# Cross attention and a mixture of experts on one core: routing per batch, scattered notes, two early tiles of expert 0

## The chip, the cores and the metric

The kernel runs on one core of a Trainium2 chip. The metric is the device time in microseconds (us) of one execution. Before the change it was 859.76 us, the median of three runs (859.4 to 862.01).

## The reference

The input x has 4 batches of 512 rows of 512 numbers, in float32. With LN(x) = (x - mean)/sqrt(var + 1e-5) over the last axis, the reference does two things one after the other:

```
# 1: cross attention, per batch b; ctx is 4 x 512 x 512, mask marks valid context rows
scores = LN(x) @ ctx.T / sqrt(512);  scores = where(mask, scores, -1e30)
x = x + softmax(scores) @ ctx            # zero where a batch has no valid row
# 2: mixture of experts over all 2048 rows, 8 experts, top 2
n = LN(x);  logits = n @ router.T        # 2048 x 8
top 2 of the logits; gates = softmax over these two values
h = n @ w_in[e].T  (2048 wide, halves a and b);  y_e = (silu(a) * b) @ w_out[e].T
x = x + sum over the two experts of gate * y_e + bias
```

With the inputs that the reference draws, evaluating its router gives the experts 557, 582, 342, 411, 801, 614, 495 and 294 rows. In tiles of 128 rows that is 5, 5, 3, 4, 7, 5, 4 and 3 tiles, 36 in all. Batches 0 and 1 give expert 0 together 277 rows.

## The kernel before

Every large product is done in three passes of TensorE matmuls (high times high, high times low, low times high part), so each operand is split: ScalarE (ACT) writes the high part, and VectorE (DVE) or GpSimd (POOL) subtracts it from the original to get the low part. Each engine executes one hand-written queue of instructions, in the order in which the code issues them; semaphores order the engines among each other. SyncE (SP) issues the large DMAs, POOL the indirect ones.

Stage 1, attention, goes over 16 tiles of 128 rows (n = 4b + j). In slot n, PE turns (transposes) the normalised rows of tile n+1, computes the scores of tile n, turns the probabilities of tile n-1 and does the readout of tile n-2. DVE in the same slot does the low part of the rows (`rows_lo`, L931), the scaling of LN1 for tile n+2 (`normalise`, L925), the row maximum (L947), the low part of the probabilities (L953), and the residual with the statistics of LN2 (L964 to L971). ACT does the high parts, the exponential (L706), and LN2's scaling (`normalise2`, L720). In slot 3 of a batch PE also turns the LN2 rows of the batch before and multiplies them with the router (`logits`, L541). POOL adds the bias to the rows (L360) and stores them as the base of the output.

Stage 2, routing, starts when the logits of all 16 tiles are there. DVE runs a sequence of small dependent instructions over tables of 16 tiles by 8 experts (L1069 to L1155): the two best experts of each row, gates, and counts; PE sums ranks and counts with matmuls (L598 to L600); one-hot tables for the slot of each row and matmuls over them (L606) give each slot its token and gate; last the plan (which tile has which expert) is written and `plan_ready` raised. Then the first rows are gathered by index (POOL, L412).

Stage 3 is a loop over tiles of 128 slots. Here PE does in `tile(t)`: `up` of chunk 1 (12 matmuls, L626), turn of chunk 0's product (L484), `up` 2, turn 1, `down` 0 (6 matmuls, L644), turn of the next rows, `up` 3, turn 2, `down` 1 and 2, turn 3, `up` 0 of tile t+1, `down` 3. For every chunk ACT computes silu (L826) and the high part of the turned product (L831), DVE the product (L1176) and the low part (L1180). DVE ends a tile with `product(t+1, 0)`, then `y_out` (L1188: the result in PSUM times the gate, into SBUF), then `win_lo(3)`; `tile(t+1)` starts on it with `product(t+1, 1)`. POOL adds the result to the output by an indirect DMA (L458). Where the next tile has another expert, ACT splits its weights (L756) and DVE (`win_lo`, L1162) and POOL (`wout_lo`, L396) do the low parts, behind the work of the tile. Where it has the same expert, each of the three runs a tiny copy (L811, L1166, L407) that only raises the semaphores. The loop body is under an `If` on a flag, and the flags are read from SBUF into a register by `value_load`: one on PE (whether the tile is live), two on DVE (live, and whether the expert changes).

## Time and profile before

| what | value |
|---|---|
| median of the runs | 859.76 us |
| span of the profiled execution | 860.2 us |
| PE busy | 802.8 us, 93% of the span |
| mean granted clock of PE | 0.968 of full speed |
| attention, to the last logits | to 158.3 us |
| routing, to the first `up` | 158.3 to 201.6 us |
| 36 tiles and one more `up` | 201.6 to 847.0 us |

The profile is of one execution, whose span from first to last instruction is 860.2 us; the page shows nothing of it outside that span, and the span is 0.4 us over the median. PE's clock is granted at one of two levels, 1.2 GHz (0.5) or 2.4 GHz (1.0).

### The profile page before, as it was taken

Reading aid. Unit: us, or ns where it says so; the run is one execution under the profiler, and the core shown is the slowest. Engines: PE = TensorE matmul, PEld = TensorE weight load, DVE = VectorE, ACT = ScalarE, POOL = GpSimd, SP = SyncE. Lnnn points to the kernel's source line nnn. Section 1 sums busy time; section 2 is a strip of 40 time slices with the busy share of each in tenths; the row PEclk is TensorE's granted clock in tenths of the full one; section 3 lists DMA queues with packets and bytes.
Section 4 is the critical chain, followed back from the end, with each engine's and each line's share of the span. In section 5 each row is a group of like instructions: output and inputs, shape, how many; then the busy total and the mean of one; then the engine's idle time right before and its main releaser. Section 6 shows DMA issues by size and latency. Waiting matters only on the chain.

```text
span 860.2 us, 17726 instructions
## 1 busy us (share of the span) xinstructions
PE 802.8 (93%) x3892; PEld 659.5 (77%) x3893; DVE 396.0 (46%) x826; ACT 318.6 (37%) x780; POOL 323.7 (38%) x371
## 2 busy tenths in 40 slices
PE   5899999349999999999999999999999999999993
PEld 5778788248888888888888888888888888888882
DVE  4786774995222723263452272222362227226321
ACT  3555647203222622262352262222352226226321
POOL 4335253724112551246272254112173126414621
PEclk9999999759999999999999999999999999999997
DMA  8523453403611281119145128111136122811211
GB/s 279 182 90 131 156 214 123 171 0 106 250 24 24 72 286 32 24 24 329 24 178 176 26 85 279 24 24 28 33 134 219 24 32 92 267 24 24 36 25 24
DMA packets 28512, 92.48 MB, mean 108 GB/s; under 512 B 3344, under 2 KB 3344, under 8 KB 24400
## 3 DMA queue, kind: packets, MB, share of 16 engines
q1 hardware_dynamic: 19104, 68.44, 21.6%
q0 software_dynamic: 9392, 23.86, 13.1%
q8 instruction: 6, 0.10, 0.0%
q14 instruction: 10, 0.08, 0.0%
HBM read 262.95 MB, written 18.09 MB: 327 GB/s over the span
## 4 chain that ended last, share of the span: by engine, by line
PE 85%; DVE 6%; issue 2%; POOL 1%; ACT 0%; DVEq 0%; ACTq 0%; POOLq 0%
PE bank L626 46%; PE bank L644 23%; PE bank L484 7%; PE bank L526 4%; PE bank L509 3%; PE bank L541 1%; DVE work L1070 1%; POOL wout L422 1%; DVE bn L890 0%; DVE resid L964 0%; PE bank L606 0%; DVE bn L968 0%; DVE probs L1152 0%; DVE rows L925 0%; DVE wout L1113 0%
## 5 line engine op out<-in xcount | busy, mean ns | idle before, releaser
L626 PE MATMUL bank<-win,rowsT 128*128 128x512 f32 x1740 | 430.4, 397 | 0.9 <-DVE rowsT L1170 0.9
L626 PEld LDWEIGHTS bank<-win,rowsT 128*128 128x128 f32 x1740 | 318.5, 188 | 64.2 <-DVE rowsT L1170 1.1
L644 PE MATMUL bank<-wout,gT 128*128 128x512 f32 x864 | 222.4, 399 | 0.0
L1176 DVE TENSOR_TENSOR work<-bank,work 128x256 f32<-128x256 f32 x145 | 61.3, 423 | 282.4 <-ACT work L826 277.3
L644 PEld LDWEIGHTS bank<-wout,gT 128*128 128x128 f32 x864 | 154.1, 188 | 33.1 <-DVE gT L1180 6.0
L826 ACT ACTIVATE work<-bank 128x256 f32<-128x256 f32 x145 | 56.0, 386 | 321.1 <-PE bank L626 321.1
L407 POOL COPY sink_pool<-ones 128x1 f32<-128x1 f32 x119 | 21.9, 188 | 284.7 <-ACT sink_act L811 280.8
L396 POOL TENSOR_TENSOR wout<-raw_out,wout 128x1024 fp32r<-128x1024 f32 x30 | 94.0, 3150 | 33.3 <-ACT wout L756 28.4
L1180 DVE TENSOR_TENSOR gT<-bank,gT 128x256 fp32r<-128x256 f32 x144 | 60.0, 417 | 60.4 <-ACT gT L831 60.4
L1162 DVE TENSOR_TENSOR win<-raw_in,win 128x2048 fp32r<-128x2048 f32 x28 | 72.7, 2596 | 22.7 <-ACT win L756 22.7
L831 ACT ACTIVATE gT<-bank 128x256 fp32r<-128x256 f32 x144 | 54.9, 381 | 71.5 <-PE bank L484 71.5
L458 POOL DMA_INDIRECT out<-probs,idx_to x36 | 57.4, 1595 | 55.1 <-DVE probs L1188 48.8
L352 POOL TENSOR_TENSOR win<-raw_in,win 128x512 f32 (+1 forms) x30 | 39.3, 1336 | 62.6 <-ACT win L685 62.5
L756 ACT ACTIVATE win<-raw_in 128x2048 fp32r<-128x2048 f32 x32 | 61.3, 1916 | 3.0 <-issue 3.0
L484 PE MATMUL bank<-ident,work 128*128 128x128 f32 x288 | 54.7, 271 | 0.0
L484 PEld LDWEIGHTS bank<-ident,work 128*128 128x128 f32 x288 | 40.0, 139 | 18.8
L412 POOL DMA_INDIRECT rows<-xn_rows,idx x38 | 38.3, 1009 | 33.1 <-POOL idx L447 30.8
L526 PE MATMUL bank<-win,wout 128*128 128x512 f32 (+1 forms) x192 | 49.7, 409 | 0.1
L811 ACT COPY sink_act<-ones 128x1 f32<-128x1 f32 x239 | 38.8, 190 | 26.3 <-issue 23.6
L509 PE MATMUL bank<-win,rowsT 128*128 128x512 f32 (+1 forms) x192 | 47.6, 397 | 0.0
L484 PE MATMUL bank<-ident,rows 128*128 128x128 f32 x220 | 33.9, 277 | 9.7 <-DVE rows L925 4.6
L509 PEld LDWEIGHTS bank<-win,rowsT 128*128 128x128 f32 x192 | 36.9, 192 | 7.8
(149 smaller groups left out, 632.2 us busy)
## 6 DMA issues: line engine op xcount, KB each, us to landing
raw_in<-w_in SPq DMA_DIRECT2D x152, 1024.0 KB
raw_out<-w_out SPq DMA_DIRECT2D x152, 512.0 KB
raw_in<-ctx_cols SPq DMA_DIRECT2D x4, 1024.0 KB, 5.4
raw_in<-ctx_rows SPq DMA_DIRECT2D x4, 1024.0 KB, 6.3
out<-resid POOLq DMA_DIRECT2D x4, 1024.0 KB, 5.1
xn_rows<-raw_out SPq DMA_DIRECT2D x14, 256.0 KB, 2.1
resid<-x SPq DMA_DIRECT2D x1, 2048.0 KB, 11.5
resid<-x SPq DMA_DIRECT2D x2, 512.0 KB, 3.8
```

What stands on the lines that cost most here:

```text
L396: return pool.tensor_tensor(wout[:, LO, c, :], raw_out[:, c, :], wout[:, HI, c, :], ALU.subtract)
L458: pool.indirect_dma_start(out, bass.IndirectOffsetOnAxis(idx_to[:], 0), probs[:, 0, :], None, compute_op=ALU.add).then_inc(y_added, 16)
L484: mm = pe.transpose(dst[:, k * P:(k + 1) * P], src[:, k * P:(k + 1) * P], ident[:])
L509: mm = pe.matmul(b_scores[j % 2][:], rowsT[j % 2][:, s, k, :], ctx_part(par, 0, v, k), start=False, stop=(m == 3 * KD))
L526: mm = pe.matmul(b_read[:], probsT[j % 2][:, s, k, :], ctx_part(par, 1, v, k), start=(m == 0), stop=(m == 3 * KM - 1))
L626: mm = pe.matmul(b_h[c][:], rowsT[0][:, s, k, :], win[:, v, c, k * CF:(k + 1) * CF], start=(m == 0), stop=(m == 3 * KD - 1))
L644: mm = pe.matmul(b_y[:], gT[c % 2][:, s, k, :], wout[:, v, c, k * D:(k + 1) * D], start=(c == 0 and m == 0), stop=(c == CHUNKS - 1 and m = ...
L756: return act.activation(dst[:, HI, c, :], raw[:, c, :], ACT.Copy)
L826: act.activation(silus[c % 2], b_h[c][:, 0:CG], ACT.Silu).then_inc(silu_done, 1)
L1162: dve.tensor_tensor(win[:, LO, c, :], raw_in[:, c, :], win[:, HI, c, :], ALU.subtract).then_inc(win_ready[c], 1)
L1176: dve.tensor_tensor(gated[c % 2], b_h[c][:, CG:CF], silus[c % 2], ALU.mult).then_inc(g_done, 1)
L1180: dve.tensor_tensor(gT[c % 2][:, LO, :, :].rearrange("p k q -> p (k q)"), b_gT[c % 2][:, 0:CG], gT[c % 2][:, HI, :, :].rearrange("p k q -> ...
```

## The change

Routing is done for one batch at a time. Two batches late, DVE does the top-2 and counts of batch b-2 at the end of slot 0 of batch b (`route_first`, `route_second`, `route_count`) and the gates and places at the end of slot 1 (`route_gates`, `route_slots`). For each of the 8 (tile, choice) pairs of a batch POOL scatters a note of three words (token, gate, target row) to its place in a table in DRAM. Expert e has a fixed region of 18 tiles of places there, so that a place needs only the rank, and not the counts of later batches. The table is read back by one DMA. The one-hot tables and their 32 matmuls go. The loops over batches are unrolled.

The first 256 rows of expert 0 from batches 0 and 1 are the two "lead" tiles. Tile 0 is written out by hand on every engine, woven into the routing of batches 2 and 3; tile 1 waits for the plan. The weights of expert 0 are split earlier, two on ACT between slots 14 and 15.

In the loop, the tiny copies go (`If` without `Else`), and semaphores count experts, not tiles. PE reads three values a tile from SBUF (live, expert of t, expert of t+1), DVE four (live, next expert, change flag, and in `y_out` the place). The bias is no longer added by POOL in attention: `y_out` adds it to the result before the gate multiplies (the two gates of a row sum to 1). `y_out` is now two instructions and stands behind `win_lo(3)`. LN1's scaling stays on DVE. SP stores the base rows.

```diff
+            def y_out(t, lead=False):
+                dve.wait_ge(y_part, 4 * t + CHUNKS + 2)
+                dve.tensor_tensor(probs[:, 0, :], b_y[:], bias_bc, ALU.add).then_inc(y_copied, 1)
+                dve.wait_ge(y_added, 16 * t + 16)
+                dve.wait_ge(y_copied, t + 2)
+                gate = lead_notes_f[:, t, GATE:GATE + 1] if lead else notes_f[:, bass.ds(place_at_tile(dve, t), 1), GATE]
+                dve.tensor_scalar(probs[:, 1, :], probs[:, 0, :], gate, None, ALU.mult).then_inc(y_scaled, 1)
             def tile(t, lead=False):
-                next_changed = dve.snap(dve.value_load(plan[0:1, 1, bass.ds(t + 1, 1)], min_val=0, max_val=1))
+                next_e = expert_at_tile(dve, t + 1)
+                next_changed = flag_at_tile(dve, CHANGED, t + 1)
...
                 product(t + 1, 0)
-                y_out(t)
-                win_lo(3, t + 2, next_changed)
+                win_lo(3, next_e, next_changed)
+                y_out(t, lead)
...
+                if b >= 2:                      # in slot(b, j) on DVE
+                    if j == 0:
+                        route_first(b - 2); route_second(b - 2); route_count(b - 2)
+                    if j == 1:
+                        route_gates(b - 2); route_slots(b - 2)
...
+            first_win_lo(0)                     # DVE behind slot 15
+            route_first(B - 2)
+            probs_lo(TT - 1)
+            route_second(B - 2)
...
+            x_lo(0)
+            root_out(B + 1, EARLY)
+            residual(TT - 2)
+            route_count(B - 2)
+            residual(TT - 1)
...
+            product(0, 2)
+            route_first(B - 1)
+            g_lo(0, 1)
+            route_second(B - 1)
+            route_count(B - 1)
+            product(0, 3)
+            route_gates(B - 1)
+            route_slots(B - 1)
+            g_lo(0, 2)
+            first_wout_lo(2)
+            x_lo(1)
+            g_lo(0, 3)
+            first_wout_lo(3)
+            plan_runs()
+            product(1, 0)
...
+            y_out(0, lead=True)
+            plan_tiles()
+            plan_out()
```

(`route_first` is a copy out of PSUM and 6 more instructions, `route_second` 6, `route_count` 2 or 3, `route_gates` 3, `route_slots` 8 or 9, `plan_runs` 8, `plan_tiles` 5, `plan_out` 8; those of routing work on 8 experts by 4 tiles, 32 numbers a partition.)

## Rows read from the trace of the kernel before

**Rows 1.** The page: span and the chain that ended last, by engine.

```profile
span 860.2 us, 17726 instructions
PE 85%; DVE 6%; issue 2%; POOL 1%; ACT 0%; DVEq 0%; ACTq 0%; POOLq 0%
```

**Rows 2.** Stages: stretch, length, busy of PE, PEld, DVE, ACT, POOL, clock, DMA.

```profile
158.30:201.60 43.30, 15.60 (x80) 14.99 (x81) 39.02 (x63) 7.34 (x13) 22.99 (x12) 0.57 0.23 79
201.60:847.00 645.40, 645.40 (x3036) 525.24 (x3036) 246.22 (x508) 222.62 (x617) 231.95 (x290) 1.00 0.33 98
```

**Rows 3.** DVE in order of time, routing: start, length, line, operation, [idle before].

```profile
162.46 8.91 DVE L1070 TENSOR_TENSOR work<-work,rows 128x128 f32<-128x128 f32 x1
...
177.36 0.18 DVE L1104 CAST slots_i<-slots 128x32 int32<-128x32 f32 x1
177.58 0.18 DVE L1105 TENSOR_SCALAR places_i<-slots_i 128x32 int32<-128x32 int32 x1
...
190.49 0.49 DVE L1132 SCALAR_TENSOR_TENSOR rows<-rows 1x336 f32<-1x336 f32 x1
...
199.03 0.14 DVE L1155 CAST in_use<-rows 1x1 int32<-1x1 f32 x1
```

**Rows 4.** DVE in slots 8 to 10 of attention.

```profile
84.65 1.29 DVE L890 BATCH_NORM_STATS2 bn<-resid 128x6 f32 x2
...
92.88 1.24 DVE L900 TENSOR_SCALAR ve<-mvs 128x8 f32<-128x8 f32 x1
...
96.06 0.55 DVE L925 TENSOR_SCALAR rows<-resid,mvs,rstd 128x512 f32 x1 [0.24 <-DVE shift L917]
```

**Rows 5.** PE in the same slots, turning the rows of tile 12.

```profile
96.73 0.65 PE L484 MATMUL bank<-ident,rows 128*128 128x128 f32 x4 [1.05 <-DVE rows L925]
```

**Rows 6.** ACT in slot 15: the copies for the router.

```profile
133.12 1.08 ACT L727 ACTIVATE raw_out<-bank 128x512 f32<-128x512 f32 x2 [2.04 <-PE bank L484]
```

**Rows 7.** POOL's gather by index: count, shortest, median and longest, ns.

```profile
L412 POOL DMA_INDIRECT rows<-xn_rows,idx x38: 982/1006/1070, 195.0 to 837.9; - x38
```

**Rows 8.** PE around the change to another expert at 436.5 us.

```profile
436.52 2.89 PE L626 MATMUL bank<-win,rowsT 128*128 128x512 f32 x12
...
442.36 1.63 PE L644 MATMUL bank<-wout,gT 128*128 128x512 f32 x6
...
454.34 2.89 PE L626 MATMUL bank<-win,rowsT 128*128 128x512 f32 x12
```

**Rows 9.** DVE at the same change.

```profile
437.38 0.74 DVE L1188 TENSOR_SCALAR probs<-bank,gate_of 128x512 f32<-128x512 f32 x1
438.04 3.52 DVE L1162 TENSOR_TENSOR win<-raw_in,win 128x2048 fp32r<-128x2048 f32 x1
441.48 0.41 DVE L1176 TENSOR_TENSOR work<-bank,work 128x256 f32<-128x256 f32 x1
441.81 0.41 DVE L1180 TENSOR_TENSOR gT<-bank,gT 128x256 fp32r<-128x256 f32 x1
```

**Rows 10.** POOL at the same change: three low parts in a row.

```profile
435.83 10.34 POOL L396 TENSOR_TENSOR wout<-raw_out,wout 128x1024 fp32r<-128x1024 f32 x3 [4.06 <-ACT wout L756]
```

**Rows 11.** The line `win_lo` on DVE: four a change.

```profile
L1162 DVE TENSOR_TENSOR win<-raw_in,win x28: 2281/2292/3520, 281.9 to 794.9; 128x2048 fp32r<-128x2048 f32 x28
```

**Rows 12.** DVE across the loop's end, one tile later.

```profile
456.57 0.75 DVE L1188 TENSOR_SCALAR probs<-bank,gate_of 128x512 f32<-128x512 f32 x1 [2.48 <-DMA out<-probs,idx_to]
...
459.06 0.42 DVE L1176 TENSOR_TENSOR work<-bank,work 128x256 f32<-128x256 f32 x1 [1.67 <-issue]
```

**Rows 13.** ACT across one load of a flag and its `If`.

```profile
421.95 0.38 ACT L831 ACTIVATE gT<-bank 128x256 fp32r<-128x256 f32 x1
422.76 1.92 ACT L756 ACTIVATE win<-raw_in 128x2048 fp32r<-128x2048 f32 x1 [0.43 <-issue]
```

**Rows 14.** A plain tile: `y_out`, next product; PE's turn that needs it.

```profile
829.51 0.75 DVE L1188 TENSOR_SCALAR probs<-bank,gate_of 128x512 f32<-128x512 f32 x1 [0.74 <-PE bank L644]
...
834.70 0.38 PE L484 MATMUL bank<-ident,work 128*128 128x128 f32 x2
```

More of the change, by code:

```diff
@@ L380, in _ @@
                 ctx_lo(1, 0, k)
-            pool.wait_ge(bias_in, 16)
-            batch(0, first=True)
-            with pool.Fori(1, B - 1) as b:
-                batch(b)
-            batch(B - 1, last=True)
-            base_out(B - 1)
-            pool.wait_ge(read_done, TT + 2)
-            for c in range(CHUNKS // 2, CHUNKS):
-                pool.wait_ge(win_hi[c], 1)
-                pool.tensor_tensor(win[:, LO, c, :], raw_in[:, c, :], win[:, HI, c, :], ALU.subtract).then_inc(win_ready[c], 1)
@@ new lines, in splits @@
+            def splits(t):
+                next_e = expert_at_tile(pool, t + 1)
+                next_changed = flag_at_tile(pool, CHANGED, t + 1)
+                for c in range(CHUNKS - 1):
+                    wout_lo(c, next_e, next_changed)
+            pool.wait_ge(plan_ready, 1)
+            pool.wait_ge(notes_in, 16)
+            for b in range(2, B):
+                pool.wait_ge(xn_stored[b], 32)
+            next_rows(2)
+            for b in range(B):
+                pool.wait_ge(out_based[b], 16)
@@ L463, in _ @@
+            add_y(0, lead=True)
+            next_rows(3)
+            splits(1)
+            add_y(1, lead=True)
+            with pool.Fori(LEAD, LEAD + SLOT_TILES) as t:
+                live = flag_at_tile(pool, LIVE, t)
                 with pool.If(live != 0):
-                    tile(t)
-            used = pool.snap(pool.value_load(in_use[0:1, 0:1], min_val=1, max_val=SLOT_TILES))
-            pool.wait_ge(gathered, 16 * used + 32)
+                    wout_lo(CHUNKS - 1, expert_at_tile(pool, t), flag_at_tile(pool, CHANGED, t))
+                    next_rows(t + 2)
+                    splits(t)
+                    add_y(t)
@@ L555, in slot @@
                     rows2_turn(b - 1, 1)
-                if not (first and j == 0):
-                    probs_turn(n - 1, j - 1)
+                if n:
+                    probs_turn(n - 1)
                 if second:
@@ L561, in slot @@
                     logits(b - 1, 1)
-                if not (first and j < 2):
-                    read(n - 2, b - 1 if j < 2 else b, j - 2)
+                if n >= 2:
+                    read(n - 2)
                 if second:
@@ L791, in _ @@
-            normalise2(B - 1, 3, tail=True)
-            rows2_copy(B - 1, 2)
-            rows2_copy(B - 1, 3)
+            for n in range(TT):
+                slot(n // TB, n % TB)
+                if n == TT - 2:
+                    first_win_hi(0)
+                    first_win_hi(1)
+            first_win_hi(2)
             first_win_hi(3)
-            act.wait_ge(gate_exp, 1)
-            act.activation(gate_out[:], gate_in[:], ACT.Exp).then_inc(gate_exp, 1)
-            def split(kind, c, r, flag, used=None):
+            act.wait_ge(scores_done, TT + 2)
@@ L1126, in _ @@
-            ends_1 = ends[0:1, :].unsqueeze(1).to_broadcast((1, SLOTS_T, E))
-            le = small_plan[0:1, :].rearrange("p (t e) -> p t e", e=E)
-            tile_no = lane_ids[0:1, 0:SLOTS_T]
-            expert, run_end, expert_next, run_start, other = (plan_f[:, i, :] for i in range(5))
-            step(dve.tensor_tensor(le, ends_1, tile_no.unsqueeze(2).to_broadcast((1, SLOTS_T, E)), ALU.is_le))
-            step(dve.tensor_reduce(expert, le[:, :, 0:E - 1], AX, ALU.add))
-            step(dve.scalar_tensor_tensor(out=le, in0=le, scalar=float(P), in1=ends_1, op0=ALU.mult, op1=ALU.add))
@@ L1206, in _ @@
-            win_lo(0, 1, changed)
-            x_lo(0)
-            win_lo(1, 1, changed)
-            for c in range(CHUNKS // 2, CHUNKS):
-                dve.wait_ge(wout_hi[c], 1)
-                dve.tensor_tensor(wout[:, LO, c, :], raw_out[:, c, :], wout[:, HI, c, :], ALU.subtract).then_inc(wout_ready[c], 1)
-            for c in (2, 3):
-                win_lo(c, 1, changed)
-            product(0, 0)
-            with dve.Fori(0, SLOT_TILES) as t:
-                live = dve.snap(dve.value_load(plan[0:1, 3, bass.ds(t, 1)], min_val=0, max_val=1))
+                win_lo(3, next_e, next_changed)
```

1124 lines of the change are left out of this document (602 added, 522 removed).

## The prediction, made before the changed kernel ran

> **What bounds the kernel now.** I read the page's chain of waits first: PE holds 85% of the span of 860.2 us, DVE 6% [rows 1]. Then the busy time by stage. In the 645.4 us of the expert loop PE is busy all of the time, at full clock; in the 43.3 us of routing it is busy for 15.6, most of it warming matmuls and one-hot sums, at a mean clock of 0.57, while DVE is busy for 39.0 [rows 2]. So two things count: how much of the routing stage goes under PE work, and whether PE stays unbroken in the loop. Third I read the loop instruction by instruction. A tile is 454.34 - 436.52 = 17.82 us [rows 8], the same with and without a change of expert. So the splits of the weights are hidden before. How narrowly is to be seen at the change: DVE's product for chunk 1 starts at 441.48 and its low part at 441.81, ending at 442.22; `down` 0, which needs that low part, starts at 442.36 on PE [rows 8, 9]. The cover is 0.14 us.
>
> The sum is made on the profiled span. The median is 0.4 us below it; I take that off at the end.
>
> **Routing and the lead tiles: what is won.** One instruction on 32 numbers a partition takes 0.18 us and the next starts 0.22 us after it [rows 3]. Batch 0's routing is 15 such at the end of slot 8 and 11 at the end of slot 9, 26 x 0.22 = 5.7 us. DVE is the bound just there: from 84.65 it works without a gap until LN1's scaling of tile 12 at 96.06, and PE has already waited 1.05 us for that [rows 4, 5]. So the 5.7 us go onto the path, less about 1.0 if L900, which took 1.24 for what else takes 0.2, isn't held up again: 4.7 us. Bounds: 0, if PE's other work took its place, to 6.
>
> Batch 1's routing (28 instructions, 6.2 us) falls into slots 12 and 13, where DVE has no statistics of a next batch to do. It comes out 4.3 us late at the row maximum of slot 14. Behind it ACT now has two weight splits of 1.92 us [rows 13] ahead of the router copies, for which it had 2.04 us to spare before [rows 6]. 4.3 + 3.8, less 2.0 and some 0.9 of PE's own queue, is 5.2 us. Bounds 2 to 7.
>
> From there I laid the new queues side by side by durations of the rows. PE has 21.3 us of work from the third batch's last logits to the fourth's (readouts, turns, three `up`, logits) and waits about 5 (1.9 for ACT, whose splits stand ahead of the last probabilities, 2.7 for LN2's chain of small steps). In the old clock of the trace the last logits so end at 173.0 instead of 158.3, but with three quarters of tile 0's `up` done. Behind them the end of the stage is a chain on DVE: `route_first` to `route_slots` of batch 3, 28 instructions, 6.2; a wait for silu 3 and its tables 1.9; low parts of tile 0 with two weight halves and the next rows, 5.0; `plan_runs` 2.0; product and `y_out` 1.9; `plan_tiles` with four wide operations (one such of 336 numbers is 0.49) 2.1, `plan_out` 1.7 [rows 3]. 173.0 + 20.8 = 193.8. With the 4.7 us of batch 2 the plan is there at 198.5, the old one at 199.2 [rows 3]. Now tile 0 is wholly done by then, and tile 1's first `up` too. Old loop body 0 started at 204.4, new body 1 starts about 1 us after the plan, 199.5 to 202. Gain: 17.8 + about 4 = 22 us.
>
> POOL must keep up: 32 scatters at the gather's 1.0 us each [rows 7] (nearest row; 1.6 if they cost what the add into the output does). 8 x 1.0 for batch 2 stand before `wout_lo(1)`, which PE needs for `down` 1 of tile 0: just in time at 1.0, some 4 us late at 1.6, of which 2 would show. DVE's 8.91 us instruction in the old stage, which takes 0.3 elsewhere, ran while POOL split weights [rows 3]; such a collision costs the new chain 0 to 5 more. And PE's gaps may cost it clock again. I take 2 us for all of these (0 to 8). Gain 20, bounds 12 to 27.
>
> **The loop: what is paid.** The plain tile first. `y_out`'s second instruction needs the first one's end (829.5 + 0.7), a load of the place, then itself; then comes the loop's end. From `y_out`'s start to the next product it took 459.06 - 456.57 = 2.5 us with two loads, when only issuing was in the way [rows 12]. A load and its `If` take up to 422.76 - 421.95 = 0.8 us; I take 0.45 for the load alone (bounds 0.2 and 0.8) [rows 13]. 830.2 + 0.1 + 0.45 + 2.5 + 0.4 (three loads instead of two, one `Else` less) = 833.6, and PE's turn is at 834.70 [rows 14]. Product 0.35: hidden with some 0.7 to spare. At 0.8 a load it is gone.
>
> At a change there is nothing to spare. `win_lo(3)` could start 0.66 earlier with `y_out` out of its way, but it is held in any case (3.52 us against a median of 2.29), so I let it end at 441.5 as before [rows 9, 11]. Before, `y_out` ran ahead of it (437.38) and its issue cost was hidden under its 3.5 us [rows 9]. Now it stands behind it:
> - add of the bias, PSUM to SBUF, 0.7: to 442.2
> - its semaphore 0.1 and the load of the place 0.45: 442.75
> - from there to the product, by the 2.5 above, +0.45 for a third load, -0.4 for the `Else`: 445.3
> - product and low part until PE can go, 0.75: 446.05, where PE now starts `down` 0 at 442.36 [rows 8].
>
> That is 3.7 us a change. There are 28/4 = 7 changes, all in the loop, before and after (tile counts are the same, 36: the lead takes 256 of expert 0's 557 rows and leaves 3 tiles) [rows 11]. 7 x 3.7 = 26 us. The floor, with loop and loads free: 0.7 + 0.1 + 0.5 + 0.75 - 0.35 of old distance = 1.7 a change, 12 us (7 if `win_lo(3)` also ends 0.66 earlier). The ceiling: the gate instruction is SBUF to SBUF, and POOL is inside its three low parts until 446.17 [rows 10]; if it waits for all of them, it ends at 446.7 and PE goes at 447.5, 5.1 a change, 36 us. `win_lo(3)` itself shows such a hold [rows 11].
>
> A rule of the Trainium skill bears on that ceiling ("SBUF — State Buffer", section "SBUF: two separate sides"): GpSimd and VectorE share a port pair as an exclusive lock for a whole instruction, for VectorE operations in a two-port mode or with two SBUF inputs. By that rule the gate instruction waits at least for the POOL instruction under way, to about 443.9, which is still earlier than the issue of the product at 445.3, so it would add nothing unless POOL's next one also goes first.
>
> The tiny copies that go were all beside PE's work: 0. PE's two more loads: it had shown no gap at the loop's end with one; two more are 0.9 us of its issue. A bubble, if any, would come 34 times; I take 0, bound 0.3 each, 10 us. The Trainium skill ("TensorE: Matmul & The Clock Gate", "Architectural detail: the array is 16× 32×32, not 1× 128×128") gives TensorE a queue of 64 instructions; by it the sequencer can be that far ahead and the bubble is 0.
>
> The end: `y_out` of the last tile lies open, two instructions and a load instead of one, +1 us.
>
> Sum: 860.2 - 20 + 26 + 1 = 867.2, less 0.4: 867 us.
>
> **The rivals.**
> 1. Routing wins and the loop holds (other side). Mechanism: DVE's issue between `win_lo(3)` and `product(t+1, 1)`. It decides from a product start of 442.0 us in the old clock, 0.5 later than before; at that nothing is paid. For it: PE was never held there. Against it: two instructions of 0.7 and 0.5 that depend on each other already exceed it. Time 860 - 22 + 1 = 839; with only the floor of 12, 851. So "faster" spans 839 to 857.
> 2. POOL's port makes the stall 5.1 a change and PE, or the plain tile on DVE, gets a bubble at every loop end: 860 - 18 + 36 + 1 = 879 without the bubble, up to 889 with it. For it: the 3.52 us row. Against it: DVE got its turn between two of POOL's.
> 3. Routing in attention buys nothing, since DVE is full there: gain 12, stalls 12: 861, no change. That the change doesn't do what it says I leave out: the plan chain is clearly shorter.
>
> **How the numbers follow.** Forecast (stall 3 to 4.3 a change, gain 16 to 24): 0.47, own range 860 to 875. Rival 2: 0.14. Rival 1: 0.15 at the floor, 0.13 with none. Rival 3: 0.11. A difference of 0.3% is 2.6 us, about what a measurement of this kernel can tell from none. Faster by more than that 0.30, within 0.09, slower 0.61. The range of 8 in 10 leaves out the fastest tenth (below 844) and the slowest (above 883).
>
> **What would show it.** In the trace after: PE idle before `down` 0 or the turn of chunk 1 seven times, released by DVE, 3 to 4 us each; plain tiles still 17.8. DVE's product behind `y_out` with "issue" before it. The plan within 2 us of 199, tile 0 done by then. PE waiting 4 to 6 us in slots 9 to 11 for DVE. The forecast is wrong if tiles with a change stay at 17.8 (then 839), or if the loop's body 1 starts after 210.

## The result, and the profile after

| | before | after |
|---|---|---|
| median of the runs, us | 860.49 (859.40 to 862.01) | 906.08 (905.29 to 906.98) |
| ratio, 95% interval | | 1.0521 [1.0499, 1.0543] |
| span of the profiled execution, us | 860.2 | 904.6 |
| PE busy, us | 802.8 | 820.1 |
| mean granted clock of PE | 0.968 | 0.957 |
| first `up` of tile 1's body | 222.3 | 209.9 |
| from one tile to the next, same expert | 17.84 | 17.97 |
| added by one change of expert | 0 | 6.7 |
| start of the last write to the end of the span | 11.3 | 14.2 |

The kernel is slower, as forecast, but by 45.6 us and not by 7, outside the range. Interval by interval (PE's turn of the next rows marks each tile), the profiled executions differ so: the loop starts 12.4 us earlier; 7 changes x 6.7 add 46.9; the 34 intervals, each about 0.13 longer, add 4.3; the end adds 4.2, 1.3 before the last write and 2.9 behind it; tile 1's first `up`, in part at half the clock, adds 1.4. -12.4 + 46.9 + 4.3 + 4.2 + 1.4 = 44.4, which is the difference of the spans.

The longest of what PE waited for in the kernel after, over the whole span (releaser; us in total, times, longest):

```profile
PE bank L495 <- DVE work L1162: 28.4, 7, 4.1
PE bank L535 <- DVE resid L982: 7.3, 1, 7.3
PE bank L616 <- DVE in_use L1094: 6.7, 1, 6.7
PE bank L495 <- DVE rows L943: 6.2, 4, 3.8
PE bank L500 <- DVE bn L913: 5.8, 1, 5.8
PE bank L554 <- ACT work L744: 3.7, 4, 3.0
PE bank L634 <- DVE gT L1166: 3.5, 7, 0.5
```

The seven waits for DVE's product in the first line are new. None of them is in the kernel before, where the product was in time by 0.14 us [rows 8, 9]. One change, DVE in order of time (start, length, line, operation, idle before it):

```profile
439.34 2.29 DVE L1134 TENSOR_TENSOR win<-raw_in,win 128x2048 fp32r<-128x2048 f32 x1 [1.61 <-ACT win L752]
441.55 0.42 DVE L1162 TENSOR_TENSOR work<-bank,work 128x256 f32<-128x256 f32 x1
442.36 3.71 DVE L1134 TENSOR_TENSOR win<-raw_in,win 128x2048 fp32r<-128x2048 f32 x1 [0.39 <-ACT win L752]
445.99 0.68 DVE L1172 TENSOR_TENSOR probs<-bank,resid 128x512 f32<-128x512 f32 x1
447.66 0.91 DVE L1178 TENSOR_SCALAR probs<-probs,notes_sb 128x512 f32<-128x512 f32 x1 [0.99 <-DVE probs L1172]
450.37 0.42 DVE L1162 TENSOR_TENSOR work<-bank,work 128x256 f32<-128x256 f32 x1 [1.80 <-issue]
```

These rows answer [rows 9]. `product(t+1, 0)` starts at 441.55 and `product(t+1, 1)` at 450.37, 8.8 us apart; before, the same two stood 441.48 - 437.04 = 4.4 apart. Between them are the split (3.71), the two steps of `y_out` with 0.99 between them, and 1.80 of issue before the product. POOL's split holds the gate step here for 0.4 us (0.91 for 0.49), and that costs nothing: from the start of the gate step to the product it is 450.37 - 447.66 = 2.71 us, and at a tile with no change, where nothing holds it, 251.76 - 249.05 = 2.71 as well:

```profile
249.05 0.49 DVE L1178 TENSOR_SCALAR probs<-probs,notes_sb 128x512 f32<-128x512 f32 x1 [1.00 <-DVE probs L1172]
251.76 0.42 DVE L1162 TENSOR_TENSOR work<-bank,work 128x256 f32<-128x256 f32 x1 [2.23 <-issue]
```

PE at the same change:

```profile
450.85 0.44 PE L495 MATMUL bank<-ident,work 128*128 128x128 f32 x2 [4.04 <-DVE work L1162]
451.18 2.47 PE L634 MATMUL bank<-wout,gT 128*128 128x512 f32 x6
453.44 1.06 PE L495 MATMUL bank<-ident,rows 128*128 128x128 f32 x4
454.15 3.45 PE L616 MATMUL bank<-win,rowsT 128*128 128x512 f32 x12
```

PE waits 4.04 us. And then the six matmuls of `down` 0 take 2.47 us, where they take 1.63 in [rows 8], and the twelve of `up` 3.45 for 2.89. By stretch (length, PE busy, granted clock, DMA share, GB/s):

```profile
444.00:447.00 3.00, 2.81 (x13) 1.00 0.49 147
447.00:450.50 3.50, 0.00 (x0) 1.00 1.08 360
450.50:453.00 2.50, 2.15 (x7) 0.75 0.81 329
453.00:456.00 3.00, 3.00 (x12) 0.64 1.00 381
456.00:459.00 3.00, 3.00 (x16) 1.00 1.00 312
```

The clock was at 1.0 up to the wait, PE did nothing from 447.0 to 450.5, and when it goes on part of its time is granted at the lower level: 2.5 x 0.25 + 3 x 0.36 = 1.7 us of full-speed work lost. Wait 4.05, clock 1.7 and a wait of 0.5 for the low part of a turned product (the `gT` line above) make 6.3 of the 6.7 us. That 0.5 us goes back to ACT in the tile before the new expert's:

```profile
427.05 1.91 ACT L752 ACTIVATE win<-raw_in 128x2048 fp32r<-128x2048 f32 x1 [1.18 <-issue]
```

ACT's first split starts 1.18 us behind the instruction before it, as its own two register loads stand between them (0.43 with one before, [rows 13]). DVE's first `win_lo` needs that split, and what stands behind it comes later with it. The kernel e9 below shows that the loads are the cause: with them elsewhere the wait is all but gone.

### The profile page after: what moved, and what is told of

It is laid out like the page before. It is cut to its first block, busy times and chain, and to the rows that moved or that the text cites. A ratio compares the mean times of both kernels' runs of the same rounds, so it can differ in the third digit from the quotient of the medians.

```text
span 904.6 us, 16505 instructions
## 1 busy us (share of the span) xinstructions
PE 820.1 (91%) x3824; PEld 660.4 (73%) x3825; DVE 396.5 (44%) x821; ACT 292.8 (32%) x545; POOL 305.7 (34%) x270
## 4 chain that ended last, share of the span: by engine, by line
PE 68%; DVE 10%; issue 9%; ACT 5%; DVEq 2%; ACTq 1%; DMA 1%; POOL 1%; SPq 0%; POOLq 0%
PE bank L616 34%; PE bank L634 20%; PE bank L495 6%; PE bank L535 4%; PE bank L518 3%; ACT win L752 3%; DVE win L1134 2%; PE bank L554 1%; DMA raw_in<-ctx_cols 1%; DVEq L235 1%; DVE work L1162 1%; DVE probs L1172 1%; DVE gT L1166 1%; DVEq L232 1%; DVE resid L982 1%
## 5 line engine op out<-in xcount | busy, mean ns | idle before, releaser
L616 PE MATMUL bank<-win,rowsT 128*128 128x512 f32 x1740 | 439.8, 402 | 6.7 <-DVE in_use L1094 6.7
L634 PE MATMUL bank<-wout,gT 128*128 128x512 f32 x864 | 233.6, 412 | 6.1 <-DVE gT L1166 3.5
L634 PEld LDWEIGHTS bank<-wout,gT 128*128 128x128 f32 x864 | 159.1, 194 | 43.7 <-DVE gT L1166 10.9
L453 POOL DMA_INDIRECT out<-probs,both_idx x36 | 57.8, 1605 | 258.4 <-DVE probs L1178 250.9
L1134 DVE TENSOR_TENSOR win<-raw_in,win 128x2048 fp32r<-128x2048 f32 x31 | 83.2, 2685 | 24.9 <-ACT win L752 24.9
L407 POOL DMA_INDIRECT rows<-xn_rows,both_idx x36 | 45.9, 1275 | 52.1 <-PE bank L495 39.8
L356 POOL TENSOR_TENSOR win<-raw_in,win 128x512 fp32r<-128x512 f32 x30 | 39.6, 1344 | 66.2 <-ACT win L701 66.1
L535 PE MATMUL bank<-win,wout 128*128 128x512 f32 x192 | 52.1, 424 | 7.3 <-DVE resid L982 7.3
L518 PE MATMUL bank<-win,rowsT 128*128 128x512 f32 x192 | 51.1, 419 | 0.0
L535 PEld LDWEIGHTS bank<-win,wout 128*128 128x128 f32 x192 | 37.7, 203 | 15.4 <-issue 7.5
L364 POOL DMA_INDIRECT notes<-to_note,places_i x32 | 32.3, 1010 | 27.1 <-DVE places_i L1053 18.4
```

The costliest lines, as they stand in the source:

```text
L453: pool.indirect_dma_start(out, bass.IndirectOffsetOnAxis(idx_to, 0), probs[:, 1, :], None, compute_op=ALU.add).then_inc(y_added, 16)
L518: mm = pe.matmul(b_scores[j % 2][:], rowsT[j % 2][:, s, k, :], ctx_part(b % 2, 0, v, k), start=False, stop=(m == 3 * KD))
L535: mm = pe.matmul(b_read[:], probsT[j % 2][:, s, k, :], ctx_part(b % 2, 1, v, k), start=(m == 0), stop=(m == 3 * KM - 1))
L616: mm = pe.matmul(b_h[c][:], rowsT[0][:, s, k, :], win[:, v, c, k * CF:(k + 1) * CF], start=(m == 0), stop=(m == 3 * KD - 1))
L634: mm = pe.matmul(b_y[:], gT[c % 2][:, s, k, :], wout[:, v, c, k * D:(k + 1) * D], start=(c == 0 and m == 0), stop=(c == CHUNKS - 1 and m = ...
L1134: return dve.tensor_tensor(win[:, LO, c, :], raw_in[:, c, :], win[:, HI, c, :], ALU.subtract)
```

## The experiments

Each was timed beside the kernel before, and every ratio is to that. "A change costs" is what the intervals of the profile are longer than plain ones, summed and divided by 7. "Distance" is from the start of `product(t+1, 0)` to the start of `product(t+1, 1)` on DVE at a change.

**e1: the kernel before, with the order of after.**

```diff
                 product(t + 1, 0)
-                y_out(t)
                 win_lo(3, t + 2, next_changed)
+                y_out(t)
```

> The kernel before with one edit: win_lo(3) ahead of y_out in DVE's tile. Theory A (what stands behind win_lo(3) on DVE is open at a change of expert, and PE's gap then costs clock too): y_out (0.75) now starts at about 441.5 in the old clock, the next product is issued 2.5 us after it, at 444.0 instead of 441.5, so PE waits about 2.3 us at each of 7 changes, and if the granted clock then falls for a few us another 1.5 each: 16 to 27 us slower, 876 to 887. Theory B (the loss at a change in the changed kernel comes from its weights arriving or being split late, or from its more numerous loads of flags): nothing of that is in this kernel, so 860 as before, within 2 us.

Measured: 866.72 us, ratio 1.0061 [1.0038, 1.0085]. A change costs 0.67 us, PE waits 0.2 for the product, and no clock is lost. Neither theory held: the order by itself is a small part. DVE's loads of flags show why. Here, and in the kernel after (of three loads behind the gate step two are of this line):

```profile
L1218 DVEq TENSOR_LOAD <-plan x1: 306/306/306, 293.5 to 293.5; - x1
L235 DVEq TENSOR_LOAD <-plan x2: 305/306/307, 448.1 to 449.6; - x2
```

In e1 `win_lo(3)` runs from 292.38 to 296.07, and the loads of the next body are done under it, at 293.5 and 294.3; `y_out` (0.74) then has the product right behind it, 0.66 us after its start. In the kernel after the queue of DVE stands at the gate step's wait for the add, to 446.7, so the loads come only behind `win_lo(3)` and lie open. So it is the order together with the wait between the two steps that puts the issue into the path. (The order of after with a one-step `y_out` wasn't run in the kernel after.)

**e2: the kernel after, with the order of before.**

```diff
-                win_lo(3, next_e, next_changed)
                 y_out(t, lead)
+                win_lo(3, next_e, next_changed)
```

> The changed kernel with y_out ahead of win_lo(3) again, all else as in it. Theory A: add, gate and the loop's issue run under the 2.3 to 3.5 us of win_lo(3); of the 4.0 us that PE waits at a change at most 1 remains, the clock stays at 2.4 GHz, and a change costs 0 to 1.5 us more than a plain tile instead of 6.8: 37 to 47 us off, 860 to 869. Theory B: win_lo(3) now comes later, so a change costs as much as now or more: 906 or above.

Measured: 887.75 us, ratio 1.0292 [1.0249, 1.0335]; PE waits 2.2 us a change, which costs 4.4. Neither theory: 18 us go, and most of the stall stays.

**e3: the kernel after, with its register loads moved to where the engines idle.**

```diff
             def tile(t, lead=False):                       # DVE
-                next_e = ...; next_changed = ...            # now behind product(t, 1) and g_lo(t, 0)
                 x_lo(t + 1)
+                place = place_at_tile(dve, t)               # was in y_out
...
-                up(t + 1, 0, next_e)                        # PE
+                up(t + 1, 0, expert_at_tile(pe, t + 1))     # was loaded at the loop's top
```

> The changed kernel with y_out still behind win_lo(3), but the loads of next expert and change flag on DVE moved behind the first product of the tile, the load of the place moved ahead of the last low part, and PE's load of the next expert moved from the loop's top to just ahead of the last up. Theory A: of DVE's chain at a change the 0.99 us between add and gate shrinks by the load (0.3 to 0.5), and the 2.7 us from gate to product by two loads (0.6 to 1.0): 0.9 to 1.5 us a change, 6 to 10 us, and the 0.13 us a tile that plain tiles are longer than before go too if they are PE's issue at the loop's top: 4 us. Together 10 to 14 us off, 892 to 896. Theory B with loads as the main cost: most of the 52 us that the loop is longer would go, 860 to 870. Theory B with late weights: no change, 906.

Measured: 885.87 us, ratio 1.0280 [1.0241, 1.0319]; a change costs 4.4 us, PE waits 2.3. That is more than the theory's 892 to 896 allowed. Plain intervals are back at 17.85 us, and the 0.13 us sit where PE's load was: from `up` 1, the first work behind the loop's top, to the next turn it is 2.85 us in the kernel after and 2.73 here and before. Two loads at the loop's top, as PE has here, cost nothing; three cost 0.13. At a change no issue is left before the product, but the gate step is now held:

```profile
442.58 1.64 DVE L1178 TENSOR_SCALAR probs<-probs,notes_sb 128x512 f32<-128x512 f32 x1 [0.26 <-DVE probs L1172]
```

It takes 1.64 us for 0.49, beside POOL's low parts. The hold that was hidden under the issue in the kernel after comes out when the issue goes.

**e4: `residual(14)` ahead of the routing of batch 2.** PE's longest wait, 7.26 us, is for this step of DVE: the readout of tile 15 needs the bank that `residual(14)` reads, and in the new order `route_second`, `x_lo(0)` and `root_out` stand ahead of it.

```diff
             probs_lo(TT - 1)
+            residual(TT - 2)
             route_second(B - 2)
...
             root_out(B + 1, EARLY)
-            residual(TT - 2)
```

> The changed kernel with one instruction group moved: the residual of tile 14 on DVE directly behind the low part of tile 15's probabilities, ahead of the second choice of batch 2, the low part of the first gathered rows and LN2's root chain. Theory: the readout of tile 15, which waits 7.3 us for that residual (both use one bank), starts about 4 us earlier, and the half clock behind that gap goes with it; what then ends last is LN2's chain, 1 to 2 us later than now. 3 to 7 us off, 899 to 903. Rival: the lead part is bound by the DVE chain to the plan in any case, so nothing is won, 905 to 907.

Measured: 905.12 us (900.49 to 906.44), ratio 1.0507 [1.0466, 1.0547]. The wait fell from 7.3 to 3.1 us. In the profiled run, the fastest of five, the plan was ready 8 us earlier; the other four show almost nothing. What this wait costs is so between 1 and 6 us, and stays unclear. (e7 below makes the same edit.)

**e5: the edits of e2 and e3 together.**

> The changed kernel with both earlier edits together: y_out ahead of win_lo(3), and VectorE's and TensorE's register loads moved to where those engines idle. Theory (the stall at a change of expert is what stands on VectorE between the products of the chunks 0 and 1 of the next tile): 0.34 us product, 0.68 add, 0.26 wait, 0.6 gate and 3.7 to 4.5 split make 5.6 to 6.3 us, where 4.8 would be free; TensorE waits 0.8 to 1.5 us at each change instead of 2.3, a change costs 3 to 3.5 us if the clock still drops and about 1.2 if it does not, and the time is 876 to 880 or 862 to 868 us. Rival (the two edits each took away the same 2 us, and the rest of the stall is something else): TensorE still waits 2.2 us at each change and the time is 884 to 888 us.

Measured: 882.82 us, ratio 1.0244 [1.0212, 1.0277]. The rival held, 1 us below its range: PE waits 2.3 us, as with either edit alone, and a change costs 4.4. POOL and DVE at one change:

```profile
280.43 10.51 POOL L402 TENSOR_TENSOR wout<-raw_out,wout 128x1024 fp32r<-128x1024 f32 x3 [8.04 <-ACT wout L752]
281.66 0.42 DVE L1162 TENSOR_TENSOR work<-bank,work 128x256 f32<-128x256 f32 x1
281.99 0.68 DVE L1172 TENSOR_TENSOR probs<-bank,resid 128x512 f32<-128x512 f32 x1
282.93 1.37 DVE L1178 TENSOR_SCALAR probs<-probs,notes_sb 128x512 f32<-128x512 f32 x1 [0.26 <-DVE probs L1172]
284.22 4.48 DVE L1134 TENSOR_TENSOR win<-raw_in,win 128x2048 fp32r<-128x2048 f32 x1
288.63 0.41 DVE L1162 TENSOR_TENSOR work<-bank,work 128x256 f32<-128x256 f32 x1
```

The steps stand close, and yet the products are 288.63 - 281.66 = 7.0 us apart. The gate step takes 1.37 us, though the same instruction takes 0.49 at a plain tile, and `win_lo(3)` 4.48, though it takes 2.29 where POOL is idle. POOL runs three low parts at this time, 10.51 us for what takes 2.4 each alone. The ends fit two engines that take turns at one resource, an instruction at a time. POOL's three, one by one, run to 284.01, 286.56 and 290.94. The gate step ends at 284.30, just behind POOL's first. `win_lo(3)`, issued at 284.22, ends at 288.71, 2.2 us (its own length) behind POOL's second; that is a hold of 4.48 - 2.29 = 2.2 us. POOL's third ends 2.2 us behind `win_lo(3)`. So the 0.7 us that e5 saves in issue against e2, whose distance is 7.0 us too, were given back at the port.

**e12: e5 with `y_out` in one step,** which is the test of that reading.

```diff
-                dve.tensor_tensor(probs[:, 0, :], b_y[:], bias_bc, ALU.add).then_inc(y_copied, 1)
...
-                dve.tensor_scalar(probs[:, 1, :], probs[:, 0, :], gate, None, ALU.mult).then_inc(y_scaled, 1)
+                dve.tensor_scalar(probs[:, 1, :], b_y[:], gate, None, ALU.mult).then_inc(y_copied, 1)
```

> The kernel with y_out first and the loads moved (882.8 us, TensorE still waits 2.3 us at each change), with y_out made one instruction that scales what it reads of PSUM, as in the kernel before; the bias is left out. Theory (GpSimd's and VectorE's work in SBUF take the memory port in turns: the second step of y_out, from SBUF to SBUF, waits for GpSimd's instruction in hand, 1.37 us for 0.48, and lets GpSimd's next one in ahead of win_lo(3), 4.48 us for 3.5): the products stand about 4.8 us apart instead of 7.0, TensorE waits less than 0.4 us, the clock stays up, and the time is 855 to 862 us. Rival (the port makes no difference, the step just takes its own 0.5 us and the wait ahead of it 0.26): 7 changes are 0.8 us shorter each, and the time is 875 to 880 us.

The kernel leaves out the bias, so its output isn't the reference's; it is there for the time alone. POOL's write waits for this one step.

Measured: 860.01 us, ratio 0.9975 [0.9952, 0.9998]: 22.8 us less than e5, for one small instruction. POOL and DVE at the same change:

```profile
280.47 10.34 POOL L402 TENSOR_TENSOR wout<-raw_out,wout 128x1024 fp32r<-128x1024 f32 x3 [8.03 <-ACT wout L752]
281.70 0.42 DVE L1162 TENSOR_TENSOR work<-bank,work 128x256 f32<-128x256 f32 x1
282.03 0.74 DVE L1175 TENSOR_SCALAR probs<-bank,notes_sb 128x512 f32<-128x512 f32 x1
282.69 3.51 DVE L1134 TENSOR_TENSOR win<-raw_in,win 128x2048 fp32r<-128x2048 f32 x1
286.12 0.41 DVE L1162 TENSOR_TENSOR work<-bank,work 128x256 f32<-128x256 f32 x1
```

The step that reads PSUM isn't held (0.74). Between the two products DVE now waits for one instruction of POOL (`win_lo(3)`, 3.51) where in e5 it waited for two, one at the gate step and one at `win_lo(3)`. The products are 4.4 us apart, as in [rows 9]. PE has no wait for a product and the clock stays up. A change still costs 1.1 us, of which 0.5 is the wait for `gT`; the rest isn't traced to a cause.

**f1: the second step alone, put into the kernel before.**

```diff
                 dve.tensor_scalar(probs[:, 0, :], b_y[:], col(gate_of, t), None, ALU.mult).then_inc(y_copied, 1)
+                dve.wait_ge(y_copied, t + 2)
+                dve.tensor_scalar(probs[:, 1, :], probs[:, 0, :], 1.0, None, ALU.mult).then_inc(y_scaled, 1)
```

> The kernel before with y_out in two steps: the first scales from PSUM as it does now, the second multiplies by one from SBUF to SBUF into probs 1, which GpSimd then writes. Theory (y_out's second step, caught between GpSimd's splits at the memory port, is enough to make the stall): TensorE waits 2 to 2.5 us for the product at each of the seven changes, the clock drops there, each change costs 3.5 to 4.5 us, and with 0.5 to 1.5 us at the end for the second step the time is 886 to 894 us. Rival (the stall needs the changed kernel's other parts, its register loads on ScalarE and GpSimd): under 1.5 us a change, 862 to 872 us.

Measured: 887.23 us, ratio 1.0294 [1.0264, 1.0324]; a change costs 3.6 us. POOL and DVE at a change:

```profile
384.33 10.49 POOL L397 TENSOR_TENSOR wout<-raw_out,wout 128x1024 fp32r<-128x1024 f32 x3 [4.04 <-ACT wout L757]
385.54 0.42 DVE L1177 TENSOR_TENSOR work<-bank,work 128x256 f32<-128x256 f32 x1
385.88 0.74 DVE L1189 TENSOR_SCALAR probs<-bank,gate_of 128x512 f32<-128x512 f32 x1
386.78 1.41 DVE L1192 TENSOR_SCALAR probs<-probs 128x512 f32<-128x512 f32 x1 [0.16 <-DVE probs L1189]
388.11 4.49 DVE L1163 TENSOR_TENSOR win<-raw_in,win 128x2048 fp32r<-128x2048 f32 x1
392.52 0.41 DVE L1177 TENSOR_TENSOR work<-bank,work 128x256 f32<-128x256 f32 x1
```

(POOL then writes `probs` 1.) Again 1.41 and 4.49, products 7.0 us apart, PE waiting 2.1. This one instruction, 0.43 us where POOL is idle, makes 26 us. (`y_out`'s own place in [rows 9] is as here; what was added is the row of L1192.)

Over the kernels, PE's wait follows the distance between the two products. "Clock" is what the lower granted clock takes in the tile of a change and the next, as a mean of the seven (in the windows above 1.7):

| kernel | distance, us | PE waits | clock | a change costs |
|---|---|---|---|---|
| before | 4.4 | 0 | 0 | 0 |
| e12 | 4.4 | 0 | 0 | 1.1 |
| e1 | 5.1 | 0.2 | 0 | 0.67 |
| f1 | 7.0 | 2.1 | 1.2 | 3.6 |
| e2 | 7.0 | 2.2 | 1.2 | 4.4 |
| e3, e5 | 6.9, 7.0 | 2.3 | 1.0 | 4.4 |
| after | 8.8 | 4.0 | 1.7 | 6.7 |

The wait that PE's row shows is the distance less 4.7 to 4.9 us, but that is not the cost. Where no clock is lost, the cost is the distance less 4.4: 0.67 in e1 for 0.7, and 2.56 in f1 at 301 us (an interval of 20.39 for 17.83) for 2.6. So nothing of the 4.4 us was free, as the cover of 0.14 us in [rows 8, 9] says. What is left of the cost has two parts: the clock, and in the kernels with after's loads the 1.1 us of e12. The three parts added come 0.1 to 0.5 us too high for f1, e2, e3, e5 and after.

**e8: `win_lo(3)` carried into the next tile's body,** where DVE idles for over 5 us, with nothing else changed.

```diff
                     product(t, c)
                     g_lo(t, c - 1)
+                    if c == 1 and not lead:
+                        win_lo(3, expert_at_tile(dve, t), flag_at_tile(dve, CHANGED, t))
...
                 product(t + 1, 0)
-                win_lo(3, next_e, next_changed)
```

> The changed kernel with its register loads where they are, and win_lo(3) alone carried into the next tile's body. Theory: the changes cost nothing, plain intervals stay at 17.97 us as TensorE's two loads stand at the loop's top, and the time is 857 to 861 us, some 4 to 5 more than with the loads moved too. Rival (the loads ahead of the first product cost more where the split is gone as well, or the carried split with two more loads delays the next product): 864 us or more.

Measured: 889.58 us, ratio 1.0328 [1.0297, 1.0360]; a change costs 4.3 us. The theory failed and the rival held. The wait for the product is gone, and PE waits for the split itself before `up` 3:

```profile
PE bank L616 <- DVE win L1134: 13.5, 7, 1.9
```

In e6, next, DVE's loads for the next tile stand elsewhere and this wait is 2.4 us, once. So it is the loads ahead of the next product, together with the two ahead of the split, that make the split late: a stall exchanged for another.

**e6, e7, e9: the carried split on the moved loads, then `residual(14)` early as well, then the last loads placed.** e6 is e3 with the carried split, e7 adds the edit of e4, e9 adds:

```diff
             def tile(t, first_wout):                        # ACT
+                next_changed = ...; next_e = ...            # were behind g_hi(t, 0)
                 silu(t, 1)
...
             def tile(t, lead=False):                        # DVE
+                now_e = ...; now_changed = ...              # were just ahead of the carried split
```

> The changed kernel with the loads moved as before, and with win_lo(3) of an expert taken out of the end of the tile before and done in the tile's own body behind g_lo(t, 0), where VectorE waits over 5 us for ScalarE's next sigmoid. Theory (the position of that one split between two products makes all of the stall, and the clock drop comes from the stall): every interval from tile to tile is 17.8 to 17.9 us, no stretch of the loop is granted half the clock, and the time is 853 to 858 us, 30 less than with the loads moved alone. Rival (ScalarE's, GpSimd's and SyncE's work at a change of expert holds TensorE as well, or the clock falls there by itself): the seven changes stay above 19 us and the time is 865 us or more.

> As the kernel before it in this list, and with residual(14) ahead of route_second as tried earlier. Theory (TensorE's 7.3 us wait at read(15) is on the path that ends in the first tile of the loop): 847 to 853 us. Rival (the plan of the tiles is what the loop waits for and it comes no earlier): 853 to 858 us, as without it.

> As the kernel with the carried win_lo(3) and residual(14) early (863.8 us; each change of expert still cost 1.1 us in one interval and 0.65 in the next), and with ScalarE's two register loads put ahead of its silu(t, 1), where it waits over 4 us for TensorE, and VectorE's loads for the carried split at the head of its tile. Theory (the rest of a change is ScalarE's split of win(0), 1.18 us late behind its own loads, and VectorE's carried split, 1.24 us late behind its own): the changed intervals fall to 17.9 to 18.3 us and the time is 851 to 856 us. Rival (the rest is the two engines' work itself, or GpSimd's hold of the memory port): they stay at 18.5 to 18.9 us and the time at 862 to 865 us.

Measured: e6 868.35 us, 1.0090 [1.0057, 1.0123]; e7 863.84 us, 1.0055 [1.0011, 1.0099]; e9 857.90 us, 0.9934 [0.9909, 0.9959]. In e6 PE's 16 us of waits for the product are gone, and a change costs 2.2 us (1.75 without one interval of 22.0): 17 us less than e3, and 10 above its theory. e7 is 4.5 us less than e6 and meets neither of its expectations, both of which built on e6's; in the profiles its loop starts 1.0 us earlier, and the interval of 22.0 isn't in it, so this too leaves the price of the wait for `residual(14)` open. e9 puts ACT's and DVE's loads into idle time: a change costs 0.98 where it cost 1.75 in e7, PE's waits for `gT` fall from 5.8 us in all to 0.3, and the kernel is faster than the one before, by less than 1%; that is 2 us above the theory's 851 to 856. All of this is placing, as DVE and ACT execute the same work.

**e10, f4: the plan earlier.** e9 with `plan_runs` and `plan_tiles` ahead of `g_lo(0, 3)`, and `plan_out` ahead of `y_out(0)`.

```diff
             x_lo(1)
+            plan_runs()
+            plan_tiles()
             g_lo(0, 3)
             first_wout_lo(3)
-            plan_runs()
             product(1, 0)
+            plan_out()
...
             y_out(0, lead=True)
-            plan_tiles()
-            plan_out()
```

> As e9_loads_at_top, with plan_runs and plan_tiles put ahead of g_lo(0, 3), where VectorE idles 3.25 us, and plan_out ahead of y_out(0). Theory (TensorE's 5.7 us at the plan are set by VectorE's place in its own list): the plan is ready 3 to 4.5 us earlier, TensorE waits 1 to 3 us for it, and the time is 3 to 4 us less than e9_loads_at_top, 847 to 852 us. Rival (GpSimd's gather of tile 2, or the notes from memory, is what the loop's start waits for next): under 1 us less.

> e10_plan_earlier once more, on the chip of the run above and with more rounds. Theory (the profile's 2.2 us are the gain): ratio to the kernel before 0.990 to 0.993. Rival (the medians': no gain over e9_loads_at_top): 0.993 to 0.996.

Measured: 0.9946 [0.9921, 0.9972] and 0.9971 [0.9953, 0.9988] (858.41 and 858.86 us). The plan was ready at 199.9 and 201.8 instead of 206.6, PE's wait for it fell from 5.7 to 1.1 us or none, and no time was won. In the second one PE waits 2.9 us for POOL's gather of the rows of a coming tile instead. The first rival held, and f4 came out just above the second one's 0.993 to 0.996, outside its theory: the plan was one of several things that end together.

**f3: ACT's first two splits behind slot 15,** on e10.

```diff
-                if n == TT - 2:
-                    first_win_hi(0)
-                    first_win_hi(1)
+            first_win_hi(0)
+            first_win_hi(1)
             first_win_hi(2)
```

> As e10_plan_earlier, with ScalarE's first_win_hi(0) and (1) behind slot 15 instead of ahead of it. Theory (they keep TensorE waiting 3.0 us for ScalarE's copy at slot 15): that wait goes, TensorE's clock does not drop around it, and the time is 2 to 4 us less than the same kernel without it. Rival (VectorE's first split and TensorE's first up(0, 0) come as much later): within 1 us of it, or slower.

Measured: 856.59 us, 0.9945 [0.9921, 0.9968], beside 0.9971 for f4 on the same chip: 2.3 us less, as the theory said, and the wait of 3.0 us at slot 15 is gone. The intervals touch, so the size is not certain.

**e11, f2: fewer dead turns of the loops.** All loops have 39 turns; for this input 36 are live before and 34 after, where two tiles are outside. e11 cuts four turns from e10, f2 two from the kernel before. On each of the five engines:

```diff
-            with dve.Fori(LEAD, LEAD + SLOT_TILES) as t:
+            with dve.Fori(LEAD, LEAD + SLOT_TILES - 4) as t:
```

> As e10_plan_earlier, with all five loops four turns shorter; the turns left out are dead ones for this input. Theory (a part of the end's extra 4.3 us is that the queues go through five dead turns where they went through three): 1.5 to 3 us less than e10_plan_earlier. Rival (the end is the last write and its landing alone): within 0.5 us of it.

> The kernel before with its five loops two turns shorter, so that one dead turn is left of three. Theory (a dead turn costs 1.2 us at the end, as between the two kernels with five and one): 2.3 us less than before, ratio 0.997. Rival (in the kernel before the dead turns pass while the last write lands): no difference.

Measured: e11 850.65 us, 0.9855 [0.9810, 0.9900], 7.8 us less than e10; f2 859.46 us, 0.9981 [0.9965, 0.9998], 1.8 less. In the profiles, from the start of the last write to the end of the span: before 860.2 - 848.9 = 11.3 us with three dead turns, f2 8.5 with one, after 14.2 with five, e11 9.6 with one. That is 1.2 to 1.4 us a turn; the medians say 0.9 and 1.9. Of e11's 7.8 us (its theory said 1.5 to 3) 4.7 are at the end; the other 3 aren't explained, and e10's own executions lie up to 7 us apart. The last steps of DVE and POOL in the kernel after, and POOL's last write in e11:

```profile
887.36 0.69 DVE L1172 TENSOR_TENSOR probs<-bank,resid 128x512 f32<-128x512 f32 x1 [0.55 <-PE bank L634]
889.05 0.48 DVE L1178 TENSOR_SCALAR probs<-probs,notes_sb 128x512 f32<-128x512 f32 x1 [1.00 <-DVE probs L1172]
890.37 1.60 POOL L453 DMA_INDIRECT out<-probs,both_idx  x1 [9.74 <-DVE probs L1178]
```

```profile
839.83 1.60 POOL L453 DMA_INDIRECT out<-probs,both_idx  x1 [9.00 <-DVE probs L1178]
```

To the end of the span it is 904.6 - 890.4 = 14.2 us, and 849.4 - 839.8 = 9.6.

## Why the prediction was wrong, step by step

- **The direction and its mechanism stood.** The forecast said that `y_out` behind `win_lo(3)` makes PE wait 3 to 4 us seven times, released by DVE, with "issue" before the product; measured are 4.0 to 4.1. The parts: add 0.7 as measured; semaphore and load 0.55, measured 0.99; from the gate step to the product 2.55, measured 2.71. Rival 1, that 0.5 us more would cost nothing, is answered by e1, where 0.66 us more cost 0.67.
- **The failed step is the price of a change: 3.7 us, measured 6.7 (26 us, measured 47).** It counted the wait and took PE to go on as before. It goes on slower: 1.7 us of clock after each wait. The sum knew of the clock in the routing stage ([rows 2], 0.57) and put it at nothing for a new 4 us hole in the loop, whose 1.00 it had read in the same rows. The second term missing is the 1.1 us that e12 has with no wait for a product and no clock lost: about half is the wait for `gT` that the loads in the tile before a change make (e7 and e9 show it); the other half stays open.
- **PE's loads: 0 taken, 0.13 us measured, 34 times, 4.3 us;** e3 takes them back. The bound of 0.3 held it. The Trainium skill gives TensorE a queue of 64 instructions ("TensorE: Matmul & The Clock Gate", "Architectural detail: the array is 16× 32×32, not 1× 128×128"), and by it the text had a bubble of 0; the measurement decides against that conclusion.
- **The port was named, and its hold on the gate step was rightly put at nothing for this kernel** (2.71 us to the product with the hold and without). What the forecast didn't price is what the hold does once the issue is out of the way: the gate step takes 1.64 us in e3, and 1.37 in e5, where POOL's next instruction also goes ahead of `win_lo(3)`. The step adds 2.5 us to the distance there (e5 against e12), which is why e2 and e5 won no more. The exclusive lock for a whole instruction (the Trainium skill, "SBUF — State Buffer", "SBUF: two separate sides") agrees with e5, e12 and f1.
- **The gain ahead of the loop: 22 less 2, measured 12.4, at the lower bound of 12,** and 1.4 of it goes again at tile 1's first `up`. The forecast's own steps can be laid beside the rows (us from the start):

| | before | forecast | measured |
|---|---|---|---|
| end of the last logits of the third batch | 141.6 | 141.6 + 4.7 + 5.2 = 151.5 | 152.2 |
| end of the last logits of all | 158.3 | 173.0 + 4.7 = 177.7 | 184.5 |
| the plan is ready | 199.2 | 198.5 | 208.9 |

The first line looks right by luck. From one batch's last logits to the next's, PE loses 6.8 us where batch 0's routing stands (4.7 taken, bound 6) and 7.0 where batch 1's stands (5.2 taken, bound 7). But it was 3.2 us earlier before both, which no term had and which isn't traced to a cause. The most is lost between the first two lines, 6 us, and 3.5 behind them, where the 2 us taken for POOL belong. PE's rows:

```profile
142.74 1.97 PE L554 MATMUL bank<-router,work 128*128 128x8 f32 x16 [2.99 <-ACT work L744]
150.27 1.95 PE L554 MATMUL bank<-router,work 128*128 128x8 f32 x16 [0.25 <-ACT work L744]
...
163.15 5.43 PE L535 MATMUL bank<-win,wout 128*128 128x512 f32 x12 [7.26 <-DVE resid L982]
...
182.69 1.85 PE L554 MATMUL bank<-router,probs 128*128 128x8 f32 x16
```

The queue of the forecast had 5 us of waits between the last logits of the third batch and of the fourth, and none for `residual(14)` behind the routing; the row shows 7.26 for it alone. The lower clock is in the windows too: 0.70 from 160 to 180, 0.83 from 180 to 220. What each wait is worth in time stays open, as several chains end together: f3 gave 2.3, e4 an unclear 1, e10 and f4 nothing.
- **The end: 1 taken, 4.2 measured.** `y_out` itself was right (1.3 before the last write). The 2.9 behind it are two more dead turns, which weren't counted: 2.4 to 2.8 by f2's and e11's rows.
- **The rivals.** Rival 2 (port and a bubble at every loop end, 879 to 889) had the right side and the bubble, not the clock. With the wait as forecast plus the clock, the bubble, the end and a gain of 12.4 less 1.4, the same sum gives 860.2 - 11.0 + 7 x (3.7 + 1.7) + 4.3 + 4.2 = 895.5; the last 9 are what else a change costs.

## What to carry to other kernels

Before an instruction is added to a helper engine's queue between two steps that the bound engine waits for, write down the distance of these steps and how much of it is free (here 0.1 of 4.4 us); a 0.4 us instruction there cost 26 us. A wait between two steps of one engine also holds back all that its queue could have issued meanwhile. Price a new wait as the wait and the slower clock behind it. Reads of registers and `If`s belong where their engine idles anyway, and a loop's dead turns are paid at the end.

## What the runs showed of the hardware that was not expected

- A small SBUF-to-SBUF step of DVE beside a row of large ones on POOL costs twice: its own hold (0.49 becomes 1.37 us), and a whole further instruction of POOL ahead of DVE's next large one (4.48 us in e5; 3.51 in e12, which waits for one of POOL's only). The same work read from PSUM takes 0.74 and costs neither.
- Equal waits do not bring equal clocks. In f1, PE waits 2.10 us at 301 and again at 393. By stretch:

```profile
301.00:303.00 2.00, 1.71 (x8) 1.00 0.98 399
303.00:305.00 2.00, 2.00 (x12) 1.00 0.99 414
391.00:393.00 2.00, 0.01 (x1) 1.00 0.95 399
393.00:395.00 2.00, 2.00 (x6) 0.52 1.07 449
395.00:397.00 2.00, 2.00 (x10) 0.63 0.96 401
```

After the first the clock stays at 1.00 (the interval is 20.4 us and the next 17.8), after the second it is 0.52 and 0.63 (21.6 and 18.0). What decides between them the runs don't show. It fell at 5 of 7 changes in f1 and e2 and at 4 of 7 in e3 and e5 (waits of 2.1 to 2.3 us), and with the 4 us waits of the kernel after each time.
- The register reads: on PE one or two at the loop's top showed no gap (before, e3), and three cost 0.13 us a tile; on ACT two and an `If` held the next instruction 1.18 us.
